# Weight write-backs issued from GpSimd's queue instead of SyncE's in a transformer layer with experts

### What is the reference?

```python
xn = layernorm(x)                                     # x: (8, 2048, 1024)
qkv = einsum('bsd,ed->bse', xn, qkv_w) + qkv_b        # 16 heads of 64
attn = softmax(q @ k.T / 8) @ v
a = einsum('bsd,ed->bse', attn, proj_w) + proj_b
# 8 experts, the best 2 of each token, FF = 4096; every expert sees every token
comb = sum(onehot(top2(gate_logits)) * softmax(top2_vals))
h = gelu(einsum('btd,edf->ebtf', xn, w1) + b1)        # exact gelu
y = einsum('ebtf,efd->ebtd', h, w2) + b2
f = einsum('ebtd,bte->btd', y, comb)
out = x + a + f
```

### What does the change do?

The write-backs of cast weights are issued by GpSimd's queue instead of SyncE's. They count on semaphores of their own, so that these are no longer shared with the loads of the second pass.

```diff
     def wb_dma(deps, dst, src, sem):
-        return b.emit("sync", deps, lambda e, o=dst, i=src: e.dma_start(o, i),
+        return b.emit("gpsimd", deps, lambda e, o=dst, i=src: e.dma_start(o, i),
                       inc=sem, k=16)
...
             wb_state["w1"][slot] = wb_dma([tok], d_cw1[e2, ft],
-                                          w1bf[slot][:, :], f"sWC1_{slot}")
+                                          w1bf[slot][:, :], f"sWB1_{slot}")
...
             wb_state["w2"][slot] = wb_dma(tmax(*toks), d_cw2[e2, dt2],
-                                          w2bf[slot][:, :], f"sWC2_{slot}")
+                                          w2bf[slot][:, :], f"sWB2_{slot}")
```

### What does the profiler show before the change?

The page is one execution under the profiler, slowest core; times in us unless marked ns, Lnnn a source line. Parts: engine busy times, 40 slices in busy tenths (PEclk is TensorE's granted clock), DMA queues, the critical chain, the costliest instruction groups (busy, mean ns, idle before and its releaser), DMA issues.

```text
span 6840.0 us, 67362 instructions; the slowest of 8 cores (6786.2 to 6840.0 us)
## 1 busy us (share of the span) xinstructions
PE 5293.9 (77%) x24635; PEld 2328.1 (34%) x24976; DVE 1521.0 (22%) x2843; ACT 1499.9 (22%) x2678; POOL 8.8 (0%) x20
## 2 busy tenths in 40 slices
PE   3566766767667676867777786968789999999998
PEld 1222322323223232323333232423334444444444
DVE  2435144252351411212212121212111000110001
ACT  3141432423314331111120202111121122112210
POOL 0000000000000000000000000000000000000000
PEclk9655555555555578989898989999899999999999
DMA  2000000000000024544545454445542222222223
GB/s 79 7 1 7 7 1 7 4 3 7 1 7 4 1 65 151 174 158 163 169 158 178 147 160 162 166 155 171 161 150 70 82 74 80 70 76 78 80 71 108
DMA packets 181009, 583.49 MB, mean 85 GB/s; under 512 B 20802, under 2 KB 20930, under 8 KB 164306
## 3 DMA queue, kind: packets, MB, share of 16 engines
q1 hardware_dynamic: 178386, 570.77, 25.5%
q0 software_dynamic: 2304, 8.39, 0.3%
HBM read 436.47 MB, written 142.61 MB: 85 GB/s over the span
## 4 chain that ended last, share of the span: by engine, by line
PE 55%; DMA 23%; DVE 10%; issue 8%; ACT 3%; SPq 2%; DVEq 0%; ACTq 0%; POOL 0%; POOLq 0%
PE pg L218 54%; DMA stg<-w 21%; DVE mqparts L468 3%; DVE w1bf L211 2%; ACT attnT L231 2%; SPq L643 1%; DVE w2bf L211 1%; DVE aot L548 1%; DVE mqbf L480 1%; DVE cols L477 1%; DVE cols L545 1%; PE pg L486 0%; DMA y<-fout 0%; DVEq L89 0%; PE pg L224 0%
## 5 line engine op out<-in xcount | busy, mean ns | idle before, releaser
L218 PE MATMUL pg<-xnT,w1bf 128*128 128x512 bf16 x8027 | 1845.9, 387 | 498.3 <-DVE w1bf L211 452.4
L218 PE MATMUL pg<-h_sb,w2bf 128*128 128x512 bf16 x8028 | 1793.0, 383 | 113.5 <-DVE ysc L762 104.2
L218 PEld LDWEIGHTS pg<-xnT,w1bf 128*128 128x128 bf16 x8192 | 802.5, 99 | 1539.4 <-issue 648.3
L231 ACT ACTIVATE h_sb<-pg,b1r_sb 128x512 bf16<-128x512 f32 x1024 | 703.6, 687 | 2826.0 <-PE pg L218 2705.0
L218 PEld LDWEIGHTS pg<-h_sb,w2bf 128*128 128x128 bf16 x8192 | 803.9, 99 | 1099.3 <-issue 157.6
L468 DVE TENSOR_REDUCE mqparts<-pg 128x1 f32<-128x1024 f32 x512 | 591.1, 1217 | 367.1 <-PE pg L218 367.1
L762 DVE TENSOR_TENSOR ysc<-pg,combbc 128x512 bf16<-128x512 f32 x256 | 176.4, 689 | 1850.3 <-PE pg L218 1850.1
L231 ACT ACTIVATE attnT<-pg 128x512 bf16<-128x512 f32 x1024 | 505.6, 768 | 322.0 <-PE pg L218 321.9
L218 PE MATMUL pg<-qh,kh 65*128 65x512 bf16 x1024 | 458.8, 619 | 0.7
L218 PE MATMUL pg<-kh,qh 64*128 64x512 bf16 x1024 | 445.9, 612 | 7.4 <-ACT kh L231 7.4
L211 DVE CAST w1bf<-stg 128x1024 bf16<-128x1024 f32 x256 | 177.7, 694 | 1204.3 <-DMA stg<-w 1204.3
(11 more groups left out here) (66 smaller groups left out, 904.7 us busy)
## 6 DMA issues: line engine op xcount, KB each, us to landing
stg<-w SPq DMA_DIRECT2D x512, 512.0 KB, 4.2
cw<-w1bf SPq DMA_DIRECT2D x256, 256.0 KB, 2.1
cw<-w2bf SPq DMA_DIRECT2D x64, 1024.0 KB, 4.8
w1bf<-cw SPq DMA_DIRECT2D x256, 256.0 KB, 2.6
w2bf<-cw SPq DMA_DIRECT2D x64, 1024.0 KB, 4.8
xring<-x SPq DMA_DIRECT2D x16, 512.0 KB, 3.4
stg<-wqk SPq DMA_DIRECT2D x32, 256.0 KB, 2.8
fxr<-x SPq DMA_DIRECT2D x16, 512.0 KB, 5.3
```

The costliest lines, as they stand in the source:

```text
L218: e.matmul(o, l, r, start=s, stop=t),
L231: e.activation(o, i, f, bias=bi, scale=sc, accum_out=a),
```

### What were the times without the change?

| | before |
|---|---|
| time, median of 4 runs | 7102.85 us (6815.67 to 7311.19) |
| the profiled execution's own time | 6841.5 us |
| its span | 6840.0 us |
| TensorE busy | 5293.9 us (77%) |
| VectorE busy, ScalarE busy | 1521.0 us (22%), 1499.9 us (22%) |
| the chain that ended last | PE 55%, DMA 23%, DVE 10%, issue 8% |
| DMA: from HBM, to HBM | 436.47 MB, 142.61 MB |
| loads stg<-w, 512 KB each | 512, median 4.2 us to landing |

### What did the forecast say?

First-pass TensorE was taken to wait for weights behind a serial load, cast and write-back loop. Saving 370 us of waits plus 60 of clock gives 6410 (profiled) or 6670 (median); forecast between them, 6540 us, range 6330 to 6780.

### What happened to the run time?

New time over old: 0.9363, so faster.

| | before | after |
|---|---|---|
| median of the runs | 7037.12 us (10 runs) | 6673.23 us (7 runs) |
| lowest | 6811.28 us | 6385.07 us |
| ratio after to before | | 0.9363, 95% interval 0.9326 to 0.94 |

The change makes the kernel 6.4% faster.

The account below looks back on a forecast made before the run.

Parts of the forecast that it names:

- Main cause: First pass: load, cast and write-back form one serial 4.55 us loop in SyncE's queue; unblocking loads saves about 370 us.
- Steady w1 tiles become bound by TensorE: First pass, w1 phases: two loads in flight give about 2.5 us per load, below the 3.46 us of a tile's matmuls.
- The stops at the end of a w1 phase: Waits behind four w2 loads, twice per expert: shrink from some 33 to 12 us per expert; about 120 of 494 stay.
- The waits before w2 matmuls: First pass: TensorE's 109.1 us of idle time before the matmuls on w2 was forecast to stay.
- DMA has room: Half busy at 163 GB/s in the rows before; 768 KB per 3.46 us would be about 227 GB/s, share near 0.7.
- The clock and the matmuls recover some 60 us: With fewer stops, granted clock (0.92 against 1.00) and w1 matmuls (239 ns against 219 ns) recover, some 60 us.
- Late write-backs hold the slots: Slower case near 7250 us: write-backs compete with two loads, slots free late, w1 tile 5.5 us; chance of slower 0.03.
- The sum: Whole kernel: 430 us saved, taking the profiled execution from 6841.5 to 6410 and the median from 7102.85 to 6670.

### Why was the prediction right?

- **Main cause: shown.** Before, SyncE's queue held, in program order, the load of a tile, its write-back, which waits for the cast, and the next load, so that one w1 tile took about 4.7 us where TensorE needs 3.45. The change takes the write-back's wait out of that queue: the idle time before w1 matmuls fell from 473.1 to 125.8 us on core 7, and the span by 402.4 us. It is not the engine that issues the write-backs, nor their DMA queue or semaphores: with every write-back left on SyncE and only placed one load later, the ratio to the kernel before was 0.9368, against 0.9363 for the change; with the write-backs on GpSimd but each load made to wait for the same casts as before, it was 0.994.
- **Steady w1 tiles become bound by TensorE: right.** The prediction put the loads at about 2.5 us each, below TensorE's 3.46, from a landing time of 4.2 us, a cast of 0.7, and two loads in flight. (The 3.46 was reckoned from 5324 weight loads in a row that lists 5219 matmuls; the steady rows give 3.45 all the same.) The waits under 5 us for w1 casts went from 194 us to 0.4 us on core 7. The 2.5 us were too low: in the stretch read after the change where loads run freely, casts follow each other at 3.1 us (3.0 in the mean of all 23 such stretches). The term that was too small is the landing time with two loads under way: the seven loads of that stretch (2620 to 2642 us) took 4.3 to 7.7 us to land, 6.2 in the median, where 4.2 had been reckoned. 3.1 is still under 3.45, but the margin is about a third of what was reckoned. In steady w1 rows with each write-back left on SyncE one load later, a load is issued only 0.2 to 0.4 us before the cast of the tile ahead, at TensorE's pace, and lands in 3.6 us (median of seven); two transfers at once are used where tiles have to catch up, and how much of the gain comes from that and how much from running a load beside the cast was not parted.
- **The stops at the end of a w1 phase shrink but stay: right in the sum.** Four w2 loads stand ahead of a w1 load twice per expert. It was forecast that about 120 of the w1 waits' 494 us would stay; 123 us stayed, in 16 stops. By stop the estimate was low (12 us per expert forecast, 123/8 = 15.4 measured), which fits loads that came at 3.1 us and not 2.5, and the rest that had been allowed for other waits did not appear. That these two errors cancelled is luck. The waits before w2 matmuls, forecast to stay, fell by 14.4 us.
- **DMA has room: right.** Within a w1 phase the forecast was 227 GB/s at a share near 0.7; the trace shows 225 GB/s at 0.68.
- **The clock and the matmuls recover some 60 us: right in kind, 46 us in size.** The busy time of the w1 matmuls fell by 40.9 us and of the w2 matmuls by 5.5. The granted clock of the first pass rose from 0.92 to 0.95 and not to 1.00. The number of long stops did not change, 16 before and after, and one of them shows what it costs: behind a stop of 7.02 us the next 32 matmuls took 9.84 us, where the steady pace (41.60 us for 192) is 6.9. That all of the lower clock comes from these stops was not shown.
- **Late write-backs hold the slots: did not happen.** This was the way in which, by the prediction, the time could have ended near 7250 us. On GpSimd's queue the w1 write-backs landed in 3.0 us in place of 2.1, and the w2 write-backs in 7.2 in place of 4.7. A w1 slot's next load comes four tiles later, and no short wait came back.
- **The sum:** 430 us were forecast, 370 from waits and 60 from the clock; on core 7 the waits before the two groups fell by 361.7 us and their busy time by 46.4, and the lowest times of the two kernels differ by 426 us (6811.28 to 6385.07). The forecast of 6540 us was put between 6410, counted from the quick profiled execution, and 6670, counted from the median; the median came out at 6673.23. The saving was sized right; the start it was taken from, halfway between a quick execution and the median, put the forecast 2% below the median. That the median came so near to 6670 is luck: single times of the changed kernel lie anywhere from 6385 to 6981 us, and the median of the kernel before was itself 7102.85 us in four runs and 7037.12 in ten.

The Trainium skill states, on the page DMA: Bandwidth & Descriptors, section Issuing engines are not separate DMA queues, that DMAs issued by several engines run on the same 16 DMA engines, and that using several saves only the time to initiate them. The runs fit the first half: the gain is the same when the write-backs stay in SyncE's queue. By the second half alone the change would have saved at most an estimated 154 us (320 write-backs at 0.48 us of SyncE's time each, as in the rows of the trace before); it saved 402 us on core 7. What SyncE's queue held besides issue time were waits, and a wait for a cast ahead of a load cost far more here than the issue.

### What carries over to other kernels?

A queue that issues loads should hold no instruction that waits for the product of those loads, unless the next loads already stand ahead of it: here, moving each write-back one load later gave 6.3% without touching another engine. Two staging buffers gave the w1 loads no overlap here, because in the queue's order the wait for the cast of one tile stood ahead of the load of the next; look in the chain of waits for a load, its consumer and a store in strict turn. What is left after such a change are the places where the order of loads serves a later need before a nearer one, here four w2 loads ahead of a w1 load.

### What did the runs show of the hardware?

- SyncE's saved issue time is not a gain by itself: with the loads serial and the write-backs on GpSimd's queue, the gap from cast to load fell from 0.55 to 0.08 us, but the median landing time of a load rose from 4.0 to 4.3 us on core 7, and the kernel gained 0.6%. In the rows read, a load is then issued 0.46 us ahead of the write-back of the tile before it and no longer 0.48 us behind it; why it lands later was not tested.
- GpSimd's queue, which the profile lists as a software queue, did not land the w1 write-backs (256 KB) later than SyncE's hardware queue in two kernels of nearly the same pace: a median of 3.0 us on GpSimd in the changed kernel, 3.3 us on SyncE with the write-backs one load later. For the w2 write-backs (1024 KB) it was the other way, 7.2 and 6.1 us. Neither transfer appears among the shares of the chain in the first pass.
- Loads took longer to land where two were under way at once: in the changed kernel seven loads of one steady w1 stretch (2849 to 2872 us) landed in 3.2 to 3.8 us, and seven of a stretch with two at once (2620 to 2642 us) in 4.3 to 7.7 us. Two at once still brought a load every 3.1 us. A 1024 KB write-back ran in the second stretch too; its share in this was not tested.
- Before a stop of 7.02 us TensorE's granted clock was 1.00 (2600 to 2632 us); behind it, it was at its lower level, 0.50 of full or 1.2 GHz, at first, and in the 6 us after that 0.83 in the mean (windows of core 7 after the change, columns as above; DMA shares of such short windows are rough):

```profile
2640.00:2643.00 3.00, 3.00 (x8) 1.03 (x7) 0.00 (x0) 0.00 (x0) 0.20 (x1) 0.50 1.02 421
2643.00:2649.00 6.00, 6.00 (x24) 2.40 (x22) 1.39 (x2) 2.06 (x3) 0.54 (x1) 0.83 0.70 236
```
